# A graph network on one core: the third layer's product with features on partitions, and one pipeline from column normalisation to projections

**Profile.** How to read it: one execution, slowest core, us unless ns; L and a number is a source line. 1 busy time by engine, 2 the same in 40 slices (tenths; PEclk the granted TensorE clock), 3 DMA queues, 4 the chain that set the end, 5 groups by cost and what they waited for, 6 DMA issues and landing times. The chain is left out here.

```text
span 1884.5 us, 31837 instructions
## 1 busy us (share of the span) xinstructions
PE 1283.0 (68%) x7804; PEld 1074.6 (57%) x7804; DVE 1160.8 (62%) x2941; ACT 924.9 (49%) x1879; POOL 1041.8 (55%) x961
## 2 busy tenths in 40 slices
PE   4576767999996889977999324456566665662671
PEld 2343435888785779977989211345555555551650
DVE  5899994777775446957521456455555655555725
ACT  0387776888880555524564131544454545430022
POOL 4777775777740033435634235677777777773211
PEclk9899898999999899988999658678777777876755
DMA  5244445999640454534545004798889888863001
GB/s 165 91 138 153 138 141 186 299 304 304 223 116 1 158 202 166 192 118 162 175 167 201 0 22 131 206 255 238 245 240 239 236 235 244 252 194 80 17 0 34
DMA packets 214314, 314.14 MB, mean 167 GB/s; under 512 B 31478, under 2 KB 159989, under 8 KB 214064
## 3 DMA queue, kind: packets, MB, share of 16 engines
q1 hardware_dynamic: 111376, 154.18, 26.0%
q0 software_dynamic: 33488, 81.02, 15.4%
q10 hardware_dynamic: 69328, 77.43, 12.8%
HBM read 223.87 MB, written 88.67 MB: 166 GB/s over the span
## 5 line engine op out<-in xcount | busy, mean ns | idle before, releaser
L1808 POOL DMA_INDIRECT e_kv<-kv_table,e_idx x392 | 394.0, 1005 | 129.4 <-issue 119.2
L441 POOL DMA_INDIRECT fr_ring<-table,src_i x392 | 389.6, 994 | 134.2 <-issue 117.3
L1822 PE MATMUL e_q<-e_qs,e_mask 128*128 128x136 f32 x784 | 163.9, 387 | 231.3 <-DVE e_wq L1923 190.9
L1822 PEld LDWEIGHTS e_q<-e_qs,e_mask 128*128 128x128 f32 x784 | 150.1, 283 | 238.0 <-issue 178.1
L1049 POOL CAST ly_af<-ly_au 128x3200 fp32r<-128x3200 uint16 x47 | 134.3, 2866 | 161.8 <-DVE ly_part L1390 74.0
L737 PE MATMUL fe_ps<-fe_space 128*128 128x400 bf16 x591 | 149.3, 397 | 78.6 <-DVE fe_space L829 65.2
L1110 PE MATMUL ly_ps<-ly_af,ly_x_high 128*128 128x256 f32 (+1 forms) x650 | 161.1, 289 | 11.5 <-ACT ly_af L1213 8.0
L737 PEld LDWEIGHTS fe_ps<-fe_space 128*128 128x128 bf16 x591 | 85.9, 145 | 141.9 <-issue 111.0
L829 DVE TENSOR_SCALAR fe_space<-fe_space,fr_key 128x400 bf16<-128x400 f16 x591 | 163.1, 341 | 2.6 <-PE fe_ps L737 1.9
L1920 DVE TENSOR_TENSOR e_prod<-e_q,e_kv 128x768 f32<-128x768 f32 x56 | 53.6, 957 | 174.9 <-DMA e_kv<-kv_table,e_idx 171.9
L1858 ACT ACTIVATE e_mask<-e_drow,e_neg_dst 128x128 f32<-128x128 uint16 x392 | 120.6, 388 | 82.8 <-DMA e_dh<-in_dsthead 60.9
(11 more groups left out here) (383 smaller groups left out, 2978.4 us busy)
## 6 DMA issues: line engine op xcount, KB each, us to landing
ly_au<-edge_counts SPq DMA_DIRECT2D x88, 800.0 KB, 4.5
sums_att<-e_row ACTq DMA_DIRECT2D x56, 532.0 KB, 4.2
q_starts<-fe_space SPq DMA_DIRECT2D x56, 476.0 KB
e_qs<-q_starts SPq DMA_DIRECT2D x56, 476.0 KB
fe_edge<-in_edgesT ACTq DMA_DIRECT2D x98, 256.0 KB
edge_counts<-fe_space ACTq DMA_DIRECT2D x25, 800.0 KB
e_drow<-dst_short SPq DMA_DIRECT2D x56, 224.0 KB
fr_ring<-table,src_i POOLq DMA_INDIRECT x392
```

The costliest lines, as they stand in the source:

```text
L441: pool.indirect_dma_start(f.ring[:, n % RB, t, 0:D], None, tab[0][:, :], bass.IndirectOffsetOnAxis(ap=src_i[:, at:at + 1].bitcast(U32), ax ...
L1808: pool.indirect_dma_start(kv[s][:, t, :], None, kv_table[:, :], bass.IndirectOffsetOnAxis(ap=idx[s][:, t:t + 1].bitcast(U32), axis=0)).the ...
L1822: last = nc.tensor.matmul(in_bank(ps_q, t, QW), mask[s][:, t, :], qs[s][:, t, :], start=True, stop=True)
```

**Starting point.**

- time, median of 3 runs: 1890.89 us (1888.94 to 1895.5)
- time of the profiled execution: 1886.26 us
- its span: 1884.5 us
- busy: PE / DVE / ACT / POOL: 1283.0 / 1160.8 / 924.9 / 1041.8 us
- stretch 1046.0 to 1118.6 us: busy PE / DVE / ACT / POOL: 5.82 / 43.27 / 15.51 / 21.39 us of 72.60
- stretch 1118.6 to 1181.0 us: busy PE / DVE / ACT / POOL: 30.33 / 35.68 / 14.70 / 28.43 us of 62.40
- stretch 760 to 1046 us (inside `layers`): busy PE / DVE / ACT / POOL: 257.81 / 147.52 / 133.06 / 123.97 us of 286.00
- granted TensorE clock in these three stretches, in their order in time (`layers` first): 0.93, 0.54, 0.80 of full speed

**Task.**

```python
# third layer
h = x * lax.rsqrt(deg_out)[:, None]
agg = segment_sum(h[src], dst, num_segments=n)
h = agg @ W
h = h * lax.rsqrt(deg_in)[:, None]
mean = jnp.mean(h, axis=0)
var = jnp.mean(jnp.square(h - mean), axis=0)
h = (h - mean) * lax.rsqrt(var + 1e-5) * gamma + beta
h = relu(h)
h = h / jnp.clip(norm(h, axis=1, keepdims=True), 1e-12)
x = layernorm(x + h)
# fourth layer, its start and its end
q, k, v, skip = (einsum('ni,hid->nhd', x, W) + b for W, b in ((Wq, bq), (Wk, bk), (Wv, bv), (Wskip, bskip)))
...
out = (agg + skip).reshape(n, h * d) @ Wo + bo
```

**Modification.** The third layer's product now takes the weights as the stationary operand, so that its result has features on partitions and nodes along the free axis. The factor 1/sqrt(in-degree) then varies along the free axis: 25 matmuls (`spread`) make a row of it that is the same on every partition, ScalarE copies it to SBUF (`row_out`), and VectorE multiplies by it as it moves the aggregation out of PSUM. ScalarE's copy of each pair (`finished`) also accumulates the sum over nodes. `batch_norm` and `project` become one stage, `middle`: one Square over all nodes with the mean as bias gives the variance, gain and offset are one number per partition, and then 13 pairs of tiles pass through relu, transposition, row norm, residual, row normalisation, transposition and products, each a few steps behind the other. All q, k and v tiles keep own buffers to the end of the stage. The skip bias is folded into the last layer's bias, and the columns of q times We come from a widened weight.

```diff
-                                for i in range(len(tiles(g))):
-                                    last = nc.tensor.matmul(here[:, i * D:(i + 1) * D], aT(g, 0)[:, i * P:(i + 1) * P], wm[:, W_L2, :], start=True, stop=True)
+                                last = nc.tensor.matmul(here[:, 0:width(g)], wm[:, W_L2, :], aT(g, 0)[:, 0:width(g)], start=True, stop=True)
                             last.then_inc(c["mm"], 1)
+
+                        def spread(g, b):
+                            if g == 2 * NG:
+                                if b < 2:
+                                    c.ready(pe, "at", g - 2 + b)
+                                else:
+                                    c.ready(pe, "rowed", b - 2)
+                                for i, j in enumerate(range(4 * b, min(4 * b + 4, NT))):
+                                    last = nc.tensor.matmul(ps_t[b % 2][:, i * P:(i + 1) * P], rs_in[:, j:j + 1].broadcast_to([P, P]), ident[:, :], start=True, stop=True)
+                                last.then_inc(c["spread"], 1)
 
                         for g in range(3 * NG):
                             if g % NG == 0:
                                 aggregate(g, range(early(g)))
                                 if g > 0:
                                     product(g - 1)
+                                for b in range(2):
+                                    spread(g, b)
                                 aggregate(g + 1, range(early(g)))
+                                for b in range(2, 4):
+                                    spread(g, b)
                                 aggregate(g, range(early(g), NT))
+                                for b in range(4, 6):
...
-                            for i, m in enumerate(tiles(g)):
-                                j = m - 2 * NT
-                                last = nc.scalar.activation(h_now[:, j, :], ps_h[g % 2][:, i * D:(i + 1) * D], ACT.Copy, scale=rs_in[:, j:j + 1])
-                            last.then_inc(c["h2"], 1)
+                            at = tiles(g)[0] % NT * P
+                            nc.scalar.activation(h_now[:, :, :].rearrange("p j f -> p (j f)")[:, at:at + width(g)], ps_h[g % 2][:, 0:width(g)], ACT.Copy,
+                                                 accum_out=pair_sums[:, g - 2 * NG:g - 2 * NG + 1]).then_inc(c["h2"], 1)
+
+                        def row_out(b):
+                            c.ready(act, "spread", b)
+                            at, end = 4 * b * P, min(4 * b + 4, NT) * P
+                            nc.scalar.activation(rs_row[:, at:end], ps_t[b % 2][:, 0:end - at], ACT.Copy).then_inc(c["rowed"], 1)
 
                         convert(0)
                         convert(1)
                         in_steps(0, 2 * NG, [(2, root), (1, near), (2, norm), (2, scale), (1, relu), (0, corr_high), (0, move), (0, evict), (0, ahead)])
+                        c.ready(act, "agg", 2 * NG - 1)
+                        for b in range(7):
+                            row_out(b)
                         in_steps(2 * NG, 3 * NG, [(0, corr_high), (1, finished), (0, ahead)])
...
-                                dve.tensor_copy(aT(g, 0)[:, 0:width(g)], ps_a[g % 2][:, 0:width(g)]).then_inc(c["right"], 1)
+                                if g < 2 * NG:
+                                    dve.tensor_copy(aT(g, 0)[:, 0:width(g)], ps_a[g % 2][:, 0:width(g)]).then_inc(c["right"], 1)
+                                else:
+                                    c.ready(dve, "rowed", 6)
+                                    at = tiles(g)[0] % NT * P
+                                    dve.tensor_tensor(aT(g, 0)[:, 0:width(g)], ps_a[g % 2][:, 0:width(g)], rs_row[:, at:at + width(g)], ALU.mult).then_inc(c["right"], 1)
-        def batch_norm():
...
-        def project():
...
+        def middle():
             with ExitStack() as st:
+                def tensor(name, shape, dt=F32):
+                    return st.enter_context(nc.sbuf_tensor(f"md_{name}", shape, dt))
+                c = Counts(sem, "md", "relu back sq root floor inv res stat var std rstd shift norm tr at mm q kv skip")
+                total, spread, columns, biased, folded = (sem(f"md_{k}") for k in "total spread columns biased folded".split())
+                kv_stored, q_stored, scattered = (sem(f"md_{k}") for k in "kv_stored q_stored scattered".split())
+                first_in, first_u, first_out = sem("md_first_in"), sem("md_first_u"), sem("md_first_out")
+                flat = h_now[:, :, :].rearrange("p j f -> p (j f)")
+                junk = tensor("junk", [P, NT, D])
+                col, b_skip = tensor("col", [P, 8]), tensor("b_skip", [P, 1])
+                gain, offset = col[:, 5:6], col[:, 6:7]
+                wq, bq = tensor("wq", [P, QW]), tensor("bq", [P, QW])
+                ring_r, ring_x = ([tensor(f"{k}{s}", [P, 2 * P]) for s in range(2)] for k in ("r", "xT"))
+                nrm, stat, mv, std = tensor("nrm", [P, 3, NT]), tensor("stat", [P, NT, 6]), tensor("mv", [P, NT, 2]), tensor("std", [P, 3, NT])
+                q_all, kv_all = tensor("q", [P, NT, QW]), tensor("kv", [P, NT, 2 * D])
...
+                bank = [st.enter_context(nc.psum_tensor(f"md_ps{k}", [P, BANK], F32)) for k in range(8)]
+                ps_r, ps_t, ps_q, ps_k = bank[0:2], bank[2:4], bank[4:6], bank[6:8]
+                ps_col, ps_row = bank[4][:, 0:3], bank[5][0:1, 0:D]
...
                 with nc.Block() as block:
                     @block.sync
                     def _(sp):
                         with nc.allow_non_contiguous_dma(reason="five numbers per edge tile"):
                             sp.dma_start(firsts[:, :], headtail[:, :, 4]).then_inc(first_in, 16)
+                        for n in range(NT):
+                            c.ready(sp, "q", n)
+                            sp.dma_start(q_table[n * P:(n + 1) * P, :], q_all[:, n, :]).then_inc(q_stored, 16)
                             c.ready(sp, "kv", n)
+                            sp.dma_start(kv_table[n * P:(n + 1) * P, :], kv_all[:, n, :]).then_inc(kv_stored, 16)
+                        sp.wait_ge(scattered, NT * 16)
                         sp.wait_ge(picked, 16 * TK)
                         sp.dma_start(q_starts[0:EP, :].rearrange("(k p e) f -> p k e f", e=P, p=TP)[:, :, 0, :],
                                      qfirst[:, :, :]).then_inc(first_out, 16)
+                        sp.wait_ge(kv_stored, NT * 16)
                         sp.wait_ge(first_out, 16)
                     @block.gpsimd
                     def _(pool):
+                        for n in range(NT):
+                            c.ready(pool, "q", n)
+                            pool.indirect_dma_start(q_starts[:, :], bass.IndirectOffsetOnAxis(ap=start_row[:, n:n + 1], axis=0),
+                                                    q_all[:, n, :], None).then_inc(scattered, 16)
+                        pool.wait_ge(q_stored, NT * 16)
                         pool.wait_ge(first_u, 1)
                         for k in range(TK):
                             pool.indirect_dma_start(qfirst[:, k, :], None, q_table[:, :],
                     @block.tensor
                     def _(pe):
+                        for k, row in enumerate((B_G2, B_B2, B_Q + 3)):
+                            last = nc.tensor.matmul(ps_col[:, k:k + 1], bc[0:1, row, :], ones[0:1, 0:1], start=True, stop=True)
+                        last.then_inc(columns, 1)
+                        pe.wait_ge(folded, 1)
+                        nc.tensor.matmul(ps_row, b_skip[:, 0:1], wm[:, W_O, :], start=True, stop=True).then_inc(columns, 1)
+                        def back(g):
+                            c.ready(pe, "relu", g)
+                            c.free(pe, "res", g, 2)
+                            for i in range(len(tiles(g))):
+                                last = nc.tensor.transpose(ps_r[g % 2][:, i * P:(i + 1) * P], ring_r[g % 2][:, i * P:(i + 1) * P], ident[:, :])
+                            last.then_inc(c["back"], 1)
+                        def turn(g):
+                            c.ready(pe, "norm", g)
+                            c.free(pe, "at", g, 2)
+                            for i, n in enumerate(tiles(g)):
+                                last = nc.tensor.transpose(ps_t[g % 2][:, i * P:(i + 1) * P], x_now[:, n, :], ident[:, :])
+                            last.then_inc(c["tr"], 1)
+                        def product(g):
+                            c.ready(pe, "at", g)
+                            for i, n in enumerate(tiles(g)):
+                                if n < 2:
+                                    pe.wait_ge(folded, 2)
+                                c.free(pe, "q", n, 2)
+                                c.free(pe, "skip", n, 2)
+                                here = ring_x[g % 2][:, i * P:(i + 1) * P]
+                                nc.tensor.matmul(ps_q[n % 2][:, 0:QW], here, wq[:, :], start=True, stop=True)
```

(159 more changed lines are left out.)

63 lines of the change are left out of this document (13 added, 50 removed).

**Outcome.** The kernel now needs 2.3% less time.

The changed kernel takes 1848.24 us (median of 4 runs, 1841.43 to 1849.63) against 1889.96 us of the kernel before in the same comparison: 41.7 us less by these medians. The ratio of the means is 0.9766, with a 95% interval from 0.9735 to 0.9797. Its profiled execution took 1849.63 us, with a span of 1847.9 us.

A forecast was written before the change was run, and what follows sets the result against it. No single engine was taken to bound the kernel where changed, but a serial chain of two stages: 92 us in place of 131 gains 39, less 5 us in `layers`, net 34: 1857 us, range 1842 to 1876 us.

The forecast's parts named there:

- the serial chain: From the last third-layer tile's eviction to attention's first gather: 131.3 us, all on the path, to become 92 us.
- What bounds the place: Where the change acts, no single engine bounds the kernel; two stages form a serial chain, with barriers letting nothing pass.
- the figure forecast: In the new stage, small totals, one Square over all nodes and the gain: about 4.5 us.
- The pace of a step: In the new stage's pipeline, 4.1 us a step for ScalarE and VectorE, waits included; 13 steps, so 53 us.
- Fill and drain: In the new stage's pipeline, filling and draining five lagged steps adds about 13 us to the 53 us of steps.
- the tail: From the projections' last scatter to attention's first gather: stays 18 us.
- The price in the layers stage: In `layers`, bound by TensorE: 25 spreading matmuls at 0.29 us each, seven copies and their wait, charged 5 us.
- The strongest rival: In the new pipeline, chain latency and low TensorE clock: 7 us a step, kernel about 1905 us; slower given 0.03.

**Why the prediction was right, and where it was off.**

The measured 1848.2 us (and 1845.3 and 1843.8 us in two repetitions of the same instructions) lie in the range of 1842 to 1876 us, 9 us under the predicted 1857: the stage was priced 10 us too high and the layers stage 2.2 too low. The main cause of the outcome is the one named: the serial chain between the last third-layer tile and attention's first gather went from 131.3 us to 82.0 us. It has two halves that need each other. With the same new instructions, but one pair of tiles at a time, the kernel took 1928.9 us in its one run, slower than the 1889.4 us of the kernel before; with the pipeline cut in two, so that only the projections no longer overlap the normalisation, it took 1855.9 us, beside 1843.8 for the uncut pipeline in the same comparison. No run pipelined pairs in the old layout, so what the turned layout is worth by itself is read from the two traces and not shown by a run: 18.1 of the 49.3 us lie in the sums and the gain (22.6 us before, 4.5 after), 29.9 between gain and last scatter, where the pipeline is.

- **What bounds the place: right.** No engine was full before. In the 22.6 us of sums and variance before the change TensorE was busy 1.6 us, VectorE 15.4, ScalarE 3.2 and GpSimd 4.4: passes over the whole tensor that waited for one another. With features on partitions, sums that ScalarE accumulates on its way and one Square with the mean as bias do that in 4.5 us, the figure forecast, though no working stood behind it.
- **The pace of a step: right in size, without its cause.** I took 4.1 us a pair, waits included, and did not say which waits; measured 4.24, so the closeness is in part luck. It is not the engines' work alone, about 3.0 us on ScalarE and 3.1 on VectorE, but a lock-step of both: ScalarE's copy of the skip columns waited for VectorE's last write of the step, the next pair's squares stood behind it in ScalarE's order, and VectorE waited for their root. With that copy moved behind the root the step took 3.42 us and the kernel 1838.9 us against 1845.3 beside it.
- **Fill and drain: the term that was too large.** I charged all 13 pairs at full price, 53 us, and 13 more for filling and draining. The whole way, first relu to last scatter, took 57.5 us, not 66. In the fill relus started 2.1 us apart, as most of the work was not there yet; the first scatter came after 13.7 us; the seven pairs of scatters from 1088.26 to 1113.67 us started 4.24 us apart; and in the drain the last nine scatters came 1.27 us apart, GpSimd's own pace of issue (0.97 us each and 0.30 between). Only about half of the steps ever cost the full price. This is 8.6 of the 10 us by which the stage came out shorter than predicted (82.0 against 92); the tail, 16.5 us and not 18, is the rest.
- **The price in the layers stage: right in kind, too small in size.** I charged 5 us for the 25 spreading matmuls and what follows them; 7.2 us were measured. With the spreading left out, the stretch at the start of the third layer fell from 11.6 us back to 4.1, which is what it was before, and the way from the last scaled tile to the last third-layer tile from 93.1 to 85.6 us (85.9 before), so all of it is the spreading. The charge took 0.29 us for a matmul, which was the mean of one record, and a matmul here is two records that overlap: eight matmuls took 1.95 us at a granted clock of 1.00 and 3.79 at 0.50. It also let part of them fall into the wait for the third layer's first inputs. Only the first eight did (at 958.47 us, 1.95 us long); later TensorE waited 4.14 us for ScalarE to copy their row out, as these copies stood behind the last scaled tile in ScalarE's order. By starts, the next two groups of eight then took 3.4 and 1.7 us, the last matmul with its copy about 0.5. And the first of these two groups stood in front of ten records of aggregation that the kernel before had done ahead of that wait: the twelve from 972.62 to 974.88 us took 2.3 us, where the two left before took 0.3. Together that is the 7.5 us by which the stretch grew, and 0.3 of them came back later in the layer.
- **The strongest rival, a pipeline at the latency of its chains and a low clock, 7 us a step:** the run with one pair at a time shows that it was no fancy, at 11.3 us a pair and a mean granted clock of 0.59. In the changed kernel, where TensorE had products in every step from the fifth on, the granted clock was 0.55 in the fill and 1.00 from 1085 us to the drain's end.

The page "ScalarE: Activation LUTs" of the Trainium skill, section "What ACT_TABLE_LOAD costs", gives 186 ns and 0.833 ns an element for an ACTIVATE, and some 93 ns more for each scale or bias that is a pointer to one number per partition. By it a relu of 256 elements with both takes about 585 ns, an estimate from that page; the trace agrees, with 586 ns in the mean of 12. A copy of 256 elements without either would take about 399 ns, again an estimate from that page; here the trace differs, with 362 ns in the mean of 12, and the measurement decides.

**What to carry to other kernels.**

A stage in which no engine is full (here VectorE was busy seven tenths of it and every other engine under half), because passes over the whole tensor wait for one another, is, by these traces, worth turning so that the statistic's axis lies along the free axis; then sums come from instructions that run anyway, gain and offset become operands of one activation, and the rest can be cut in pairs and pipelined. Price such a pipeline as fill, full steps and drain apart, since in a short one (13 pairs, five lags here) only about half of the steps are full. Then look at a full step for a pair of in-order engines that wait for each other in turn, and move the piece that nobody needs soon behind the one that is awaited; check that the order really changes, as a lag of one more at the head of a step is the same as the end of the step before.

**What the runs showed of the hardware.**

- TensorE paid twice for the wait at the third layer's start. After 4.14 us without work, 16 records of spreading took 3.79 us at a granted clock of 0.50 (the lower level, 1.2 GHz, in the stretch 969.1 to 973.0 us); the same 16 at 974.88 us took 1.95 us, at 1.00 (2.4 GHz). Of the 7.2 us that the spreading cost, 1.8 are this, and the aggregation's records behind the first group started some 0.21 us apart until 974.3 us, still at 0.50, and 0.12 apart from there on. The Trainium skill's page "TensorE: Matmul & The Clock Gate", section "What's actually happening", has two levels of the clock and the lower one after idling; the trace agrees, with the two durations above.
- With the pipeline cut in two, the granted clock stood at 0.50 for the whole 34.1 us up to the first scatter, in which TensorE was busy 12.34 us: with transpositions alone until 1095.7 us, and with the first products from 1099.1. In the 35.1 us behind it, 26.02 of them busy, it was 1.00.
- Each sum that ScalarE accumulates comes with an instruction of its own behind it, ACTIVATION_READ_ACCUMULATOR, of 0.19 to 0.21 us. There are 25 of them in the pipeline, 5.1 us of ScalarE's 38.1.
- The same instructions in three comparisons had medians of 1843.8, 1845.3 and 1848.2 us, so gains of 5 us here are better read from a stretch of the trace than from the total.
